# VectorE's program written out for all 32 tiles of a four-layer graph kernel, in place of a loop of two tiles

**Profiler page.** One profiled execution on the slowest core, in us unless ns is written; L12 is line 12 of the kernel. 1 busy time (PEld: TensorE's weight loads), 2 busy tenths in 40 slices (PEclk: granted clock), 3 DMA queues, 4 the chain that ended last, 5 costly groups with the idle time before them and its releaser, 6 DMA issues.

```text
span 1410.2 us, 34603 instructions
## 1 busy us (share of the span) xinstructions
PE 1290.8 (92%) x10255; PEld 676.9 (48%) x10255; DVE 1238.2 (88%) x4996; ACT 1273.5 (90%) x1927; POOL 783.4 (56%) x1173
## 2 busy tenths in 40 slices
PE   3999999999999999999989999999999989999985
PEld 2545544544454444554545544454554445545532
DVE  6799999989889898998989989898998989989864
ACT  1599999989999898998989989899898989989994
POOL 1246666655556565564645555565565555646664
PEclk9999999989989898998989989899998989989996
DMA  2001010111100111000111001111001110001000
GB/s 65 20 28 28 9 31 28 31 31 30 31 4 26 31 30 31 8 26 27 30 31 30 12 19 30 31 30 31 4 26 31 30 31 17 18 27 30 19 12 16
DMA packets 78723, 35.90 MB, mean 25 GB/s; under 512 B 37392, under 2 KB 78352, under 8 KB 78608
## 3 DMA queue, kind: packets, MB, share of 16 engines
q1 hardware_dynamic: 78608, 34.78, 8.8%
HBM read 22.19 MB, written 12.58 MB: 25 GB/s over the span
## 4 chain that ended last, share of the span: by engine, by line
PE 52%; ACT 19%; DVE 16%; issue 12%; POOL 1%; DVEq 1%; ACTq 0%; POOLq 0%
PE ps_v L892 13%; PE ps_v L903 10%; PE ps_a L929 6%; ACT hbuf L652 5%; PE ps_arg L882 4%; PE ps_a L939 4%; ACT wbuf L657 4%; DVE t L1368 3%; DVE srt_w L1201 3%; PE ps_b L1034 2%; ACT sbuf L647 2%; PE ps_b L1053 2%; DVE srt L1194 2%; PE ps_rank L1014 2%; ACT pexp L735 2%
## 5 line engine op out<-in xcount | busy, mean ns | idle before, releaser
L647 ACT ACTIVATE sbuf<-ps_v,b1c 128x1024 f32<-128x1024 f32 x288 | 336.7, 1169 | 42.7 <-PE ps_v L892 42.7
L892 PE MATMUL ps_v<-ebuf,w1z 64*128 64x512 f32 x1152 | 353.7, 684 | 0.0
L903 PE MATMUL ps_v<-hbuf,w2bd 64*64 64x512 f32 x2304 | 326.2, 637 | 3.4 <-ACT wbuf L657 3.2
L657 ACT ACTIVATE wbuf<-ps_v 128x1024 f32<-128x1024 f32 x288 | 308.1, 1070 | 22.3 <-PE ps_v L903 22.3
L652 ACT ACTIVATE hbuf<-sbuf 128x1024 f32<-128x1024 f32 x288 | 320.3, 1112 | 0.0
L1368 DVE SCALAR_TENSOR_TENSOR t<-wbuf,einv,t 128x512 f32<-128x512 f32 x288 | 215.6, 749 | 7.6 <-DVE t L1364 6.6
L516 POOL TENSOR_TENSOR var<-var,eps 128x4 f32<-128x4 f32 x128 | 37.0, 289 | 332.0 <-DVE var L1274 332.0
L882 PEld LDWEIGHTS ps_arg<-ranked,c16s 128*128 128x128 f16 x1792 | 85.6, 100 | 236.1 <-issue 233.7
L643 ACT ACTIVATE ebuf<-ps_arg 128x512 f32<-128x512 f32 x288 | 189.2, 657 | 2.7 <-PE ps_arg L882 2.7
L559 POOL TENSOR_TENSOR prod<-t 128x256 f32<-128x256 f32 x160 | 127.5, 797 | 96.9 <-DVE t L1368 96.9
L1201 DVE MATCH_REPLACE8 srt_w<-srt,srt_w 128x128 f32<-128x128 f32 x640 | 169.3, 276 | 0.0
(11 more groups left out here) (200 smaller groups left out, 2491.4 us busy)
## 6 DMA issues: line engine op xcount, KB each, us to landing
adj_t<-in_adj SPq DMA_DIRECT2D x32, 256.0 KB, 2.9
adj_c<-in_adj SPq DMA_DIRECT2D x32, 256.0 KB, 3.4
x_t<-in_x SPq DMA_DIRECT2D x32, 128.0 KB, 2.9
x_h<-x SPq DMA_DIRECT2D x32, 128.0 KB, 1.7
x_h<-h SPq DMA_DIRECT2D x32, 128.0 KB, 1.7
out<-ofin SPq DMA_DIRECT2D x32, 128.0 KB, 2.0
c16s<-in_table SPq DMA_DIRECT2D x1, 576.0 KB, 5.7
c32s<-in_table SPq DMA_DIRECT2D x1, 387.0 KB, 6.5
```

The costliest lines, as they stand in the source:

```text
L647: act.activation(sbuf1[q][:, :], ps_v1[:, :], ACT.Exp, bias=b1c[:, 0:1]).then_inc(s1_done, 1)
L657: act.activation(wbuf[q][:, :], ps_v2[:, :], ACT.Exp).then_inc(w_done, 1)
L892: m = pe.matmul(ps_v1[:, 512 * i:512 * i + 512], w1z[k, i, :], e_of(u)[k, :], start=True, stop=True)
L903: m = pe.matmul(ps_v2[o, 512 * e:512 * e + 512], w2bd[k, k], hbuf[q][k, 512 * i:512 * i + 512], start=True, stop=True)
```

**Old kernel.**

| what | before |
|---|---|
| time, median of 3 executions | 1409.12 us (1401.96 to 1411.13) |
| the profiled execution: its time, its span | 1412.0 us, 1410.2 us |
| PE (TensorE matmul) busy | 1290.8 us, 92% |
| DVE (VectorE) busy | 1238.2 us, 88%, 4996 instructions |
| ACT (ScalarE) busy | 1273.5 us, 90% |
| POOL (GpSimd) busy | 783.4 us, 56% |
| mean granted TensorE clock | 0.949 |
| chain that ended last, by engine | PE 52%, ACT 19%, DVE 16%, issue 12% |

**Reference program.**

```python
def reference(x, adj, theta, wk, beta, W1, b1, W2, b2):   # x [128,128,64], adj [128,128,128]
    h = relu(layernorm(x));  x = x + cheb(h, adj, theta)          # z2 = 2 L z1 - z0, four orders
    h = relu(layernorm(x));  x = x + relu(norm_adj(adj) @ (h @ wk))
    h = relu(layernorm(x));  x = x + softmax(beta * cos(h, h) + mask + 10 * adj) @ h
    h = relu(layernorm(x))
    e_k = exp(-10 * (adj[..., None] - centers) ** 2)              # 150 centers, 0.1 apart
    w = ssp(ssp(e_k @ W1 + b1) @ W2 + b2)                         # ssp(v) = softplus(v) - log 2
    return x + sum(h[:, :, None, :] * w, axis=2)
```

**Change tried.** VectorE's tiles are all written out; the loops of the other engines (`periods`) stay as they are, and so does the order of VectorE's operations.

```diff
+        def unrolled(period):
+
+            for k in range(NT // 2):
+                period(k, 0, True, k < NT // 2 - 1)
+                period(k, 1, k < NT // 2 - 1, k < NT // 2 - 1)
+
...
-            periods(dve, period)
+            unrolled(period)
             for i in range(2):
                 tree(NT - 1, UNITS - 1, (1 + UNITS - 1) % 2, i)
             combine(*of(NT // 2 - 1, 1))
```

**Predicted.** The prediction took a tight weave of TensorE, ScalarE and VectorE as the bound, no engine alone; removing 12 VectorE jumps at 5.8 us saves 70 us, less 2 us: 1409 - 68 = 1341 us, range 1330 to 1365 us.

**Effect.** Change in run time: -4.7%.

The kernel took 1342.30 us (median of 4 executions, 1341.38 to 1343.85) against 1409.68 us for the kernel before (4 executions): a ratio of 0.9534, with a 95% interval of 0.9498 to 0.9570. It is 67 us faster. The profiled executions have spans of 1342.0 us and 1410.2 us, 68.2 us apart.

A forecast was written before the change was run, and what follows sets the result against it.

The forecast's parts named there:

- 5.8 us: At VectorE's jump back, once in two tiles: 45.61 us across a jump against 39.79 us without; 12 such jumps make 70 us.
- 1.6 to 1.8 us of stall: VectorE's wait for "issue" before the centring reduction after each jump back, claimed as part of the 5.8 us per jump.
- some 4 us of slower matmuls: On TensorE behind its wait for VectorE's counts: granted clock 0.50, claimed as the rest of the 5.8 us per jump.
- a jump of another engine that might now show: At the loops kept by the other engines: a jump may now show, say 2 us, taken off the 70 us gain.
- the 68 us: Whole kernel: predicted gain, 12 x 5.8 = 70 us less 2 us, taking 1409 us to 1341 us.
- the pair of tiles that was read: One ScalarE step at 703.78, 749.39 and 789.18 us: 45.61 us across a jump, 39.79 us without, difference 5.8 us.
- The fear that a straight program has to be fetched all along: Stalls in all 28 newly written-out tiles cost 162 us, giving about 1500 us; slower by over 1% had chance 0.03.
- The milder miss: TensorE's clock still falls once a pair for another engine's jump; only stalls are saved: 1409 - 20 = 1389 us.

**Why the prediction was right, and where it was off.**

The main cause: each of the 12 backward jumps of VectorE's loop stalled VectorE by some 1.6 us right where TensorE waits for its counts; TensorE idled 2.44 to 2.77 us there in place of 0.84 us, and its clock then fell from 2.4 to 1.2 GHz for some 10 us. With VectorE written out the jumps are gone, TensorE's mean granted clock rose from 0.949 to 0.991, and 1409.7 us became 1342.3 us. That lateness at this place is enough was shown by putting it back without a jump: the written-out kernel with an unused reduction of 1.7 us at those 12 places took 1406.8 us.

- The prediction priced a jump not by its stall but by how much longer a tile across it takes, 5.8 us, and took off 12 such jumps. This held: in the new trace every tile but the first and the last takes 39.80 or 39.81 us, and the spans of the two profiled executions are 68.2 us apart, 5.7 us a jump.
- It split the 5.8 us into 1.6 to 1.8 us of stall and some 4 us of slower matmuls. With the jumps kept but matmuls that nothing reads put into TensorE's gap, the clock stayed at 1.00 and the kernel took 1368.2 us, beside 1409.9 us for the kernel before on that chip. So the falls of the clock cost (1409.9 - 1368.2) / 12 = 3.5 us a jump, and the jump without them (1368.2 - 1342.3) / 12 = 2.2 us. The one jump of a four-tile loop that had no fall behind it cost 2.0 us. The parts were right to about half a microsecond; the stall was taken a little too small, since what is lost at a jump without a fall is not VectorE's 1.6 us but some 2 us.
- It took 2 us off the 70 us for a jump of another engine that might now show. That step failed: none shows, tile after tile. That the 68 us so reached came near is in part luck: the pair of tiles that was read was one of the dearer ones. Over all 12 jumps of before a tile across one took 45.42 to 45.66 us, 45.54 us in the mean against 39.80 us without, which makes 69 us and not 70, and the medians of the time are 67 us apart.
- The fear that a straight program has to be fetched all along, with a stall in each tile, did not come true: VectorE has no such wait in any tile. The page of the profile counts 94 packets of the instruction queue before and 54 after; before, one such packet moves at a jump while the last instruction ahead of it still runs (at 722.7 us; the instruction ends at 722.86, and the next one starts at 724.68). The Trainium skill, "Runtime: NRT & Kernel Launch", section "Instruction fetch mechanics", says that instructions are fetched ahead in sequence, and that a taken branch out of what has been fetched has to wait for a transfer. The packets and the vanished stall agree with it; that the stall is the wait for this packet is not shown, as no run separates the two.
- The milder miss that it named (the clock goes on falling for another engine's jump, 1389 us) did not occur: the clock is 1.00 at every tile change from 58 to 1302 us.
- That values worked out from the loop's register cost time was not weighed beforehand. With a loop of four tiles, which keeps them in 24 tiles and has 5 jumps, the kernel took 1360.9 us: they cost next to nothing. The written-out kernel with the unused reduction has none of them and yet took the time of before.

What stays open: whether the clock falls behind a gap, and how long it then stays low. A jump of the four-tile loop cost 3.7 us on average, since the low stretches there were some 7 us and one jump had none, after idle times of TensorE that hardly differed (2.44 us with a fall, 2.46 us without). With the jump moved ahead of the cosines, the low stretches behind gaps of 1.65 to 1.85 us were some 7 us twice and 3.4 us seven times, and two jumps had none. No run tells what decides it, so 5.7 us is the price of a jump in this kernel's rhythm and not a constant.

**What to carry to other kernels.**

The "issue" wait in front of the first instruction of the loop's body, 12 times in 13 passes, was here the jump back, for it went with the jump in every run. Price such a wait by the time from one tile to the next across it against a tile without it, not by the stall alone, because what TensorE loses behind it (here 3.5 us against 2.2) is seen nowhere in the row of the wait. Write out the engine whose jump the others wait for, and leave the loops of the others if their jumps fall into waits. Where a program must stay a loop, take more tiles a pass, turn it at a place with slack (with the jump ahead of the cosines it cost 2.3 us), or give TensorE something to do in the gap.

**What the runs showed that was not expected.**

- Useless work made the kernel faster: 104 added matmuls, 8 in each pass of the loop, took 42 us off the kernel before, by keeping the clock up. TensorE's busy time fell with them, from 1290.8 to 1268.1 us.
- Much the same gap does not always bring the clock down. Of the 12 delays that were put into the written-out kernel without a jump, each with a gap of 2.45 or 2.46 us, 11 were followed by a fall and one was not; of the five jumps of the four-tile loop, four.
- With the loop turned ahead of the cosines, gaps of 1.65 to 1.85 us, in which TensorE waits for the softmax's exponentials, were followed by a fall too, behind 9 of 11 jumps and mostly a short one (0.86 over 12 us). In the written-out kernel the gaps ahead of the counts, 0.84 us for most tiles and at most 1.03 us from 58 to 1302 us, never were.
